# The down projection of a feed-forward one turn later, in two halves, with two buffers of partial sums

### What does this kernel compute?

```python
def activation_quant(x):
    scale = 127.0 / jnp.clip(jnp.max(jnp.abs(x), axis=-1, keepdims=True), EPS, None)
    return jnp.clip(jnp.round(x * scale), -128.0, 127.0) / scale
def bit_linear(x, w):            # weight_quant: ternary weights, one scale
    return jnp.einsum('bsh,oh->bso', activation_quant(x), weight_quant(w))
def subln(x, g):
    var = jnp.mean(jnp.square(x), axis=-1, keepdims=True)
    return x * jax.lax.rsqrt(var + LN_EPS) * g
...
gate = bit_linear(x, w_gate)     # 512 -> 2048
up = bit_linear(x, w_up)         # 512 -> 2048
activated = up * jnp.square(jax.nn.relu(gate))
activated = subln(activated, subln_weight)
return bit_linear(activated, w_down)   # 2048 -> 512
...
x = x + _L0_attn_ref(_layernorm(x), ...)
x = x + _L0_xattn_ref(ctx_2048, ctx_2048, _layernorm(x), ...)   # a long convolution
x = x + _L0_ffn_ref(_layernorm(x), ...)
```

### What does the change do?

The down projection of tile t-3, no longer of t-2, is done in turn t, in two halves of 8 matmuls: one after chunk 1 and one after chunk 3. The one of tile 13 comes behind the last turn, into a bank of its own. The final of tile t-4 stands first in VectorE's turn t. The partial sums of squares (`ss`) have two buffers, so the first square of a tile no longer waits for the sum of the tile before (`s_sm`). ScalarE quantises the tile before ahead of the fourth relu and squares chunks 0 and 1 ahead of the third; GpSimd rounds it ahead of the fourth gain. The integers wait for the transposing DMA that read their buffer two tiles ago, where they waited for that tile's down projection; the transposing DMA now waits for the latter. SyncE issues that transfer first in a turn.

```diff
 PE
-        def down(t, r, turned, first=False):
-            pe.wait_ge(d_a8t[r].sem, turned * 16)
...
+        def down(t, r, turned, part, first=False, bank=DB):
+            if part == 0:
+                pe.wait_ge(d_a8t[r].sem, turned * 16)
+                if first:
+                    pe.wait_ge(m.s_tern.sem, PIECES)
+                elif bank is DB:
+                    wait(pe, s_fin, t - 1, 1)
+            for k in range(part * FK // 2, (part + 1) * FK // 2):
+                mm = pe.matmul(bank, act8t[r][:, k, :], down_w[:, k, :], start=(k == 0), stop=(k == FK - 1))
+            if part == 1:
+                mm.then_inc(s_dn.sem, 1)
...
-            if last:
-                down(t - 2, r, pair, first=not final_first)
+                if down_parts > 0 and n % 2 == 1:
+                    down(t - 3, 1 - r, pair - 1 + r, n // 2, first=down_parts == 1)
...
         schedule(turn, pe.Fori)
+        for part in range(2):
+            down(NT - 3, 1, NT // 2 - 1, part, bank=bank_13)
 ACT
-                wait(act, s_sm, t - 1, 1)
...
+            elif last:
+                square(t, 1, r)
             relu(t, 2)
...
+            elif after:
+                quantise(t - 1, 1 - r)
             relu(t, 3)
 DVE
+            if finals:
+                final(t - 4, r, pair - 2)
+            greatest(t - 1, 2, 1 - r)
             chunk(t, 0)
-            if final_first:
-                final(t - 3, 1 - r, stores)
...
             greatest(t - 1, 3, 1 - r)
+            scale(t - 1, 1 - r)
             chunk(t, 1)
...
+            scale_b(t - 1, 1 - r)
             greatest(t, 0, r)
+            chunk(t, 2)
             if isinstance(t, int) and 2 <= t <= 5:
                 add_up_half(dve, H2 - 2 + (t - 2) // 2, (t - 2) // 2, t % 2)
-            scale_b(t - 1, 1 - r)
-            chunk(t, 2)
 POOL
             if some(read):
+                pool.wait_ge(d_a8t[r].sem, read * 16)
 SP
         def turn_act(t, r):
             wait(sp, s_a8, t, 1)
+            if some(t - 1):
+                apart(sp)
+                wait(sp, s_dn, t - 2, 1)
```

More of the change, by code:

```diff
@@ L1087, in ffn @@
     a = [t[:] for t in toep]
-    asq, ss = sb("asq", [P, C]), sb("ss", [P, IC + 1])
+    asq, ss = sb("asq", [P, C]), two("ss", [P, IC + 1])
     act_w = [m.big[:, 0:FF], m.big[:, FF:2 * FF]]
@@ L1094, in ffn @@
     sm, r4, cr, mb, bm, rb, qs = (sb(n, [P, 1]) for n in ("sm", "r4", "cr", "mb", "bm", "rb", "qs"))
-    fd = two("fd", [P, 1])
+    fd = sb("fd", [P, NT])
     ot = two("ot", [P, C])
@@ L1129, in schedule @@
         turn(1, 1, last=False)
[L1130 to L1133, removed]
+        turn(2, 0, pair=1, parts=0, finals=0)
+        turn(3, 1, pair=1, parts=1, finals=0)
+        turn(4, 0, pair=2, finals=1)
+        turn(5, 1, pair=2)
         with fori(3, NT // 2 - 1) as i:
             for r in range(2):
-                turn(2 * i + r, r, pair=i, stores=i - 2 + r)
-        turn(NT - 2, 0, pair=NT // 2 - 1, stores=NT // 2 - 3, rows=False)
-        turn(NT - 1, 1, pair=NT // 2 - 1, stores=NT // 2 - 2, rows=False, more=False)
+                turn(2 * i + r, r, pair=i)
+        turn(NT - 2, 0, pair=NT // 2 - 1, rows=False)
+        turn(NT - 1, 1, pair=NT // 2 - 1, rows=False, more=False)
     turned_a, turned_b = m.ps[:, 4, :].bitcast(BF16), m.ps[:, 6, :].bitcast(BF16)
     turned_14 = [turned_a, turned_b]
-    turned_15 = [m.ps[:, b, :].bitcast(BF16)[:, 0:C] for b in (5, 3, 2, 1)]
-    last_bank = m.ps[:, 0, :]
+    turned_15 = [m.ps[:, b, :].bitcast(BF16)[:, 0:C] for b in (4, 3, 2, 6)]
+    bank_13, last_bank = m.ps[:, 5, :], m.ps[:, 0, :]
     HF = FF // 2
@@ L1201, in sync @@
         turn_rows(3, 1)
-        for t in range(3, 5):
-            place_next(t + 3)
+        place_next(6)
+        turn_act(1, 1)
+        turn_rows(4, 0)
+        for t in (4, 5):
             turn_act(t - 2, t % 2)
+            if t == 5:
+                sp.wait_ge(m.s_red.sem, H2)
+            store(t - 4, t % 2)
+            place_next(t + 3, t // 5)
             turn_rows(t + 1, (t + 1) % 2)
[L1206 to L1212, removed]
+        with sp.Fori(3, 6) as i:
             for r in range(2):
+                turn_act(2 * i + r - 2, r)
+                store(2 * i + r - 4, r)
                 place_next(2 * i + r + 3, 1)
-                turn_act(2 * i + r - 2, r)
                 turn_rows(2 * i + r + 1, 1 - r)
[L1217 to L1222, removed]
+        for t in range(12, NT):
+            turn_act(t - 2, t % 2)
+            store(t - 4, t % 2, 1)
             if t + 3 < NT:
                 place_next(t + 3, 1)
[L1225 to L1228, removed]
+            if t + 1 < NT:
+                turn_rows(t + 1, (t + 1) % 2)
         for t in range(NT - 4, NT):
@@ L1241, in turn_conv_part, with turn @@
             mm.then_inc(s_turned.sem, 1)
-        def down(t, r, turned, first=False):
-            pe.wait_ge(d_a8t[r].sem, turned * 16)
[L1245 to L1253, removed]
+        def down(t, r, turned, part, first=False, bank=DB):
[9 more added lines that the diff above has]
+                mm.then_inc(s_dn.sem, 1)
+        def turn(t, r, after=True, last=True, rows=True, more=True, pair=0, parts=2, finals=2):
+            down_parts = parts if after and last else 0
             pe.wait_ge(d_xqt[r].sem, (pair + 1) * 16)
@@ L1306, in last_down @@
             return mm
-        wait(pe, s_fin, NT - 3, 1)
+        wait(pe, s_fin, NT - 4, 1)
         for n in range(3):
@@ L1336, in square @@
             act.activation(asq[:], a[n % 2][:], ACT.Square, scale=cf[r][:],
-                           accum_out=ss[:, n:n + 1]).then_inc(s_as.sem, 1)
+                           accum_out=ss[r][:, n:n + 1]).then_inc(s_as.sem, 1)
         def rows_scaled(t):
@@ L1350, in quantise, with turn @@
             act.activation(act_w[r], act_w[r], ACT.Identity, bias=m.magic[:, 0:1], scale=qs[:]).then_inc(s_a32.sem, 1)
-        def turn(t, r, after=True, last=True, rows=True, more=True, pair=0, stores=0, final_first=True):
+        def turn(t, r, after=True, last=True, rows=True, more=True, pair=0, parts=2, finals=2):
             relu(t, 0)
@@ L1360, in turn @@
                 rows_scaled(t + 1)
+            square(t, 0, r, after)
             if not after:
-                square(t, 0, r, after)
                 ternary(H2 // 2 - 1, 2)
+            elif last:
+                square(t, 1, r)
             relu(t, 2)
-            if after:
-                square(t, 0, r)
-            square(t, 1, r)
+            if not last:
+                square(t, 1, r)
+            elif after:
+                quantise(t - 1, 1 - r)
             relu(t, 3)
-            if after:
+            if after and not last:
                 quantise(t - 1, 1 - r)
@@ L1386, in scalar @@
                      ).then_inc(s_out14.sem, 1)
+        act.wait_ge(d_a8t[1].sem, (NT // 2 - 1) * 16)
         for n in (0, 2):
@@ L1485, in scale @@
             wait(dve, s_as, t, IC)
-            nc.vector.tensor_reduce(sm[:], ss[:], AX.X, ALU.add).then_inc(s_sm.sem, 1)
+            nc.vector.tensor_reduce(sm[:], ss[r][:], AX.X, ALU.add).then_inc(s_sm.sem, 1)
             wait(dve, s_mb4, t, IC)
@@ L1499, in scale_b @@
             nc.vector.tensor_scalar(qs[:], rb[:], cr[:], 127.0, ALU.mult, ALU.mult).then_inc(s_qs.sem, 1)
-            nc.vector.tensor_scalar(fd[r][:], bm[:], m.wmean[:, 2:3], ROOT_FF / 127.0, ALU.mult, ALU.mult
+            nc.vector.tensor_scalar(fd[:, bass.ds(t, 1)], bm[:], m.wmean[:, 2:3], ROOT_FF / 127.0, ALU.mult, ALU.mult
                                     ).then_inc(s_fd.sem, 1)
@@ L1507, in final @@
                 dve.wait_ge(d_o[r].sem, stores * 16)
-            nc.vector.scalar_tensor_tensor(ot[r][:], bank, fd[r][:], row(t), ALU.mult, ALU.add).then_inc(s_fin.sem, 1)
+            nc.vector.scalar_tensor_tensor(ot[r][:], bank, fd[:, bass.ds(t, 1)], row(t), ALU.mult, ALU.add).then_inc(s_fin.sem, 1)
         def second_turn():
@@ L1530, in second_turn, with turn @@
             rows_scale(3, 1)
-            greatest(1, 2, 1)
-        def turn(t, r, after=True, last=True, rows=True, more=True, pair=0, stores=0, final_first=True):
+        def turn(t, r, after=True, last=True, rows=True, more=True, pair=0, parts=2, finals=2):
             if not after:
@@ L1549, in turn @@
                 rows_stats(t + 2)
-            scale(t - 1, 1 - r)
-            if rows:
                 rows_mean(t + 2)
                 rows_var(t + 2)
-            wait(dve, s_mb, t - 1, 1)
+            scale_b(t - 1, 1 - r)
             greatest(t, 0, r)
+            chunk(t, 2)
             if isinstance(t, int) and 2 <= t <= 5:
                 add_up_half(dve, H2 - 2 + (t - 2) // 2, (t - 2) // 2, t % 2)
-            scale_b(t - 1, 1 - r)
-            chunk(t, 2)
             greatest(t, 1, r)
@@ L1562, in turn @@
                 rows_norm(t + 2)
+                rows_greatest(t + 2)
             chunk(t, 3)
             if rows:
-                rows_greatest(t + 2)
```

(28 more changed lines are left out.)

### What does the profiler show before the change?

One profiled execution on the slowest core, in us unless ns is written; L12 is line 12 of the kernel. 1 busy time (PEld: TensorE's weight loads), 2 busy tenths in 40 slices (PEclk: granted clock), 3 DMA queues, 4 the chain that ended last, 5 costly groups with the idle time before them and its releaser, 6 DMA issues.

```text
span 628.3 us, 9859 instructions
## 1 busy us (share of the span) xinstructions
PE 582.5 (93%) x2601; PEld 324.9 (52%) x2618; DVE 477.5 (76%) x880; ACT 464.0 (74%) x788; POOL 363.8 (58%) x330
## 2 busy tenths in 40 slices
PE   6699999999999997978999999999889979999986
PEld 4434453545354442456777777775344434444433
DVE  3628778778788684555787789988999987898863
ACT  1173677667766675348889888899988988989993
POOL 1052626172544435555777777875767776777862
PEclk9989999999999997999999999999999999999998
DMA  8794255646474636036565665653243443443431
GB/s 290 244 259 99 71 117 185 134 167 134 166 176 149 173 113 152 26 100 180 153 190 171 179 184 154 197 156 112 56 88 93 106 105 92 99 106 96 92 76 51
DMA packets 84797, 86.23 MB, mean 137 GB/s; under 512 B 42720, under 2 KB 58592, under 8 KB 84768
## 3 DMA queue, kind: packets, MB, share of 16 engines
q1 hardware_dynamic: 84768, 85.89, 50.5%
HBM read 51.71 MB, written 4.28 MB: 89 GB/s over the span
## 4 chain that ended last, share of the span: by engine, by line
PE 33%; DMA 7%; DVE 6%; POOL 4%; issue 3%; ACT 2%; SPq 0%; DVEq 0%; POOLq 0%; ACTq 0%
PE ps L843 22%; DMA act8t<-ys 6%; PE ps L1250 5%; PE ps L1262 4%; POOL ys L1623 2%; DVE mb L1481 2%; DVE toep L1477 1%; PE ps L1305 1%; POOL big L1615 1%; PE ps L1240 1%; ACT asq L1336 1%; DMA conv_part<-qo 1%; DMA toep<-krows 1%; DVE st L1407 1%; DVE ps L1420 0%
## 5 line engine op out<-in xcount | busy, mean ns | idle before, releaser
L843 PE MATMUL ps<-kv,toep 128*128 128x288 f32 x640 | 157.0, 407 | 5.9 <-DVE big L888 2.6
L843 PEld LDWEIGHTS ps<-kv,toep 128*128 128x128 f32 x640 | 120.8, 190 | 41.4 <-issue 8.1
L1262 PE MATMUL ps<-wt,xqt 128*128 128x512 bf16 x496 | 115.3, 379 | 4.6 <-DVE toep L1477 3.6
L771 POOL TENSOR_TENSOR pts<-big 128x512 f32<-128x512 f32 x64 | 84.7, 1331 | 53.6 <-ACT big L484 53.5
L484 ACT ACTIVATE big<-ps,kscale 128x512 f32<-128x512 f32 x128 | 84.9, 687 | 38.8 <-PE ps L286 36.8
L1615 POOL TENSOR_TENSOR big<-toep,wst 128x512 f32<-128x512 f32 x64 | 82.8, 1295 | 46.0 <-DVE toep L1477 44.5
L286 PE MATMUL ps<-qx,kx 128*128 128x512 f32 x128 | 75.3, 614 | 7.8 <-DMA qx<-kv 6.1
L1262 PEld LDWEIGHTS ps<-wt,xqt 128*128 128x128 bf16 x512 | 49.0, 98 | 63.6 <-DVE toep L1477 7.2
L831 POOL TENSOR_TENSOR kv<-ctx 128x768 f32<-128x768 f32 (+1 forms) x32 | 52.7, 1648 | 29.3 <-PE ps L843 22.8
L647 DVE RECIPROCAL yt<-ps 128x256 f32<-128x256 f32 (+1 forms) x24 | 54.8, 2285 | 18.8 <-PE ps L308 18.8
L896 DVE TENSOR_REDUCE qo<-big 128x2048 f32 (+1 forms) x30 | 67.7, 2258 | 0.0
(11 more groups left out here) (136 smaller groups left out, 956.3 us busy)
## 6 DMA issues: line engine op xcount, KB each, us to landing
qx<-kv SPq DMA_DIRECT2D x128, 128.0 KB, 2.4
wst<-in_wall SPq DMA_DIRECT2D x12, 1024.0 KB, 7.1
wst<-in_wall SPq DMA_DIRECT2D x48, 256.0 KB, 3.7
toep<-krows SPq DMA_DIRECT2D x32, 256.0 KB, 3.6
ctx<-in_ctxt SPq DMA_DIRECT2D x32, 192.0 KB, 2.6
qo<-in_xt SPq DMA_DIRECT2D x8, 512.0 KB, 4.0
out_y<-ot SPq DMA_DIRECT2D x16, 256.0 KB, 2.2
conv_part<-qo SPq DMA_DIRECT2D x14, 256.0 KB, 2.9
```

The costliest lines, as they stand in the source:

```text
L771: nc.gpsimd.tensor_tensor(pts[:, n % 6, :], pt[:, 0, kv, gp * C:(gp + 1) * C], pt[:, 1, kv, gp * C:(gp + 1) * C], ALU.add).then_inc(s_ps.s ...
L843: mm = pe.matmul(m.ps[:, LB * r + lb, :].rearrange("p (b s) -> p b s", s=WIDE)[:, :, 0:PAIRS], m.toep[r][:, d * P:(d + 1) * P], m.kv[r][:, ...
L1262: mm = pe.matmul(bank[:, n % 2, :], xqt[r][:, k, :], wt[:, k, n * C:(n + 1) * C], start=(k == 0), stop=(k == CK - 1))
```

### How long did it take before?

| what | value |
|---|---|
| time, median of 3 | 630.03 us (629.99 to 632.07) |
| the profiled execution: its time, its span | 630.38 us, 628.3 us |
| busy PE, DVE, ACT, POOL | 93%, 76%, 74%, 58% of the span |
| granted TensorE clock, mean | 0.989 |
| start of the first and of the 13th down projection | 457.64 us, 597.38 us |

### Faster or slower?

New time over old: 1.0115, so slower.

The changed kernel took 637.69 us (636.81 to 640.28, 4 runs) against 630.01 us before, a ratio of 1.0115 with a 95% interval of 1.0082 to 1.0148: slower by about 7.7 us. Its profiled execution took 637.17 us, with a span of 635.4 us; the granted clock was 0.987.

The account below looks back on a forecast made before the run. It took TensorE, together with a loop through ScalarE, VectorE, GpSimd and the transposing DMA, to set the feed-forward's pace. Its sum was 630.0 - 9.0 + 3.0 = 624.0 us, range 619.5 to 629.0 us.

Parts of the forecast that it names:

- the down projection's wait of 9.0 us: Feed-forward, TensorE: the wait for the transposing DMA over fourteen projections, 9.0 us, should go with a turn more of slack.
- the term of 3.0 us: Turns 2 to 5 and small waits of the steady turns: about 3 us of the 9.0 come back.
- held by VectorE near 11.7 us: Turns 2 to 5: VectorE, with 1.21 us more each for the convolution's last sums, bounds them near 11.7 us.
- relieved by the second buffer of sums: ScalarE's wait for the sum, 6.9 us in all, ends; otherwise ScalarE would become the next bound.
- The strongest way to the other side: VectorE, delayed first product: thirteen turns grow about 0.3 us each, to 634 us; slower by over 0.5% given 0.12.

### Why was the prediction wrong?

The prediction was 624.0 us, from 619.5 to 629.0 us, and the kernel took 637.69 us. The main cause is a new wait on ScalarE, in fourteen of the sixteen turns of the feed-forward. The change puts the squares of chunks 0 and 1 ahead of the third relu, but leaves the factor `cf` that they need behind chunk 1 on VectorE. ScalarE waited 19.5 us for it in all, and a steady turn (the mean of turns 8 to 13) took 12.04 us instead of 11.38 us. With `cf` made first in VectorE's turn, and nothing else changed, a steady turn took 11.08 us and the kernel 627.56 us, 0.9962 of the time before (0.9931 to 0.9994) instead of 1.0115.

A second cause stands beside it. In turn 5 SyncE now waits for the convolution's last sum ahead of issuing the transposing DMA of tile 6's rows. They were ready at 490.82 us and issued at 495.36 us; TensorE idled 4.65 us and then ran at half its clock to about 504 us. With that transfer alone moved ahead of the wait the kernel took 634.34 us, a ratio of 1.0055. With both moves it took 622.15 us, a ratio of 0.9866, so the changed kernel without these two waits is faster than the kernel before.

Point by point:

- That the down projection's wait of 9.0 us would go was right: it is 0.0 us in the changed kernel's profile. That this would show as time held only once the two new waits were out of the way: 622.15 us with both moves against 630.92 us before in the same runs, 8.8 us less. That this is close to 9.0 us is no proof that it is the same 9.0 us; no run takes it apart.
- The step that failed is the term of 3.0 us: that only about 3 us of the 9.0 would come back, in turns 2 to 5, held by VectorE, and in small waits. In the terms of that sum the kernel gave back about 16.7 us (9.0 + 7.7), by two waits that the sum did not have: the steady turns 8 to 13 took 3.9 us more than before, turns 5 and 6 took 7.1 us more and turn 7 2.4 us less.
- Turns 3 and 4, which were to be held by VectorE near 11.7 us, took 23.33 us, 11.7 us each. The number came out, but not by that cause: with `cf` made first and the same work on VectorE the two took 22.43 us, 11.2 us each.
- The prediction took ScalarE to be relieved by the second buffer of sums. That wait did end, 6.9 us, but the same squares, moved forward in the same diff, waited 19.5 us for `cf`, so ScalarE did become what held the turn. When a diff moves an instruction forward on an engine, each of its operands has to be looked up in its maker's new order; the prediction looked at the buffer and not at the factor.
- The strongest way to the other side was taken to be final and a greatest value ahead of the first product, at 634 us. The direction and nearly the size came true (637.69 us), but by luck, as the cause was another: with these two put back behind the first product the kernel took 646.57 us and a steady turn 12.61 us. Ahead of it they had filled a gap in which VectorE waits for the first relu's square.
- That SyncE's order would matter was not in the prediction at all.

Why a wait on ScalarE costs the turn is seen in what stands behind it. The third relu's gate matmuls began at 552.99 us, but the relu started at 556.66 us, behind both squares, and quantise and the fourth relu behind that. VectorE then waited 0.34 us for the squared relu of chunk 2 and 0.40 us for that of chunk 3, and its next turn began later.

The page "Perfetto Trace Analysis" of the Trainium skill, section "Tensor Engine Instruction (MATMUL, LD_WEIGHTS)", says that "ACT/DVE/GPSIMD are strict FIFO". The trace agrees: ScalarE idled 1.93 us, up to 555.03 us, ahead of the first square. The relu behind the squares could have started about a microsecond before that, by an estimate: with the squares out of its way it started 1.07 us after its first gate matmul (556.95 to 558.02 us), which here would be 554.06 us.

Taking the squares away from the wait is only half a remedy. With both put behind the third relu, `cf` left late, ScalarE idled in the same place for chunk 2's gate, 0.94 and 1.26 us in two turns, and a steady turn took 11.45 us. With `cf` first as well it took 11.61 us, so the gain of the early `cf` is not that VectorE reaches quantise's scale sooner. What fits all four is that a square can run in a gap that ScalarE has there anyway. With `cf` first alone a turn took 11.1 us, and 10.8 us where TensorE had no wait (turn 7, 510.68 to 521.47 us). What sets 11.45 against 11.61 us, and what makes up the rest of the 11.1 us, was not tried.

### What carries over to other kernels?

When a step is moved ahead on an engine that works in order, follow every operand of it to the place where it is made, small scalars included: a factor of 0.2 us that comes 2 us late stops all that stands behind. When a queue's order is rewritten, look for the one wait in it that belongs to another stage, and ask which transfers now stand behind it. Work put into another engine's gap is only free if it is ready when the gap opens.

### What was not expected of the hardware?

After waits of like length TensorE's clock was not the same in each run. At the start of turn 3 TensorE waits for the rows of its tile. In the changed kernel this wait was 2.79 us and the next matmuls ran at a granted clock of 1.00. It was 2.76 to 2.81 us in five of the variants too: behind it the clock was 1.00 in three of them, and fell to 0.50 in the two with the squares behind the third relu. With final behind the first product the wait was 2.54 us, and the matmuls behind it ran at 0.50, eight of them in 3.46 us instead of 1.90 us. The five waits of 4.19 to 4.77 us at the start of turn 6 were each followed by a stretch at 0.50. So a late transfer costs its wait, and may cost some 3 us more behind it, as at turn 6 of the changed kernel.
